# One AdaLN block, attention and top-2 experts, on eight cores: the second norm folded into weights and biases, expert columns on ScalarE, new orders on five queues

**Profiler page.** How to read it: one execution, slowest core, us unless ns; L and a number is a source line. 1 busy time by engine, 2 the same in 40 slices (tenths; PEclk the granted TensorE clock), 3 DMA queues, 4 the chain that set the end, 5 groups by cost and what they waited for, 6 DMA issues and landing times.

```text
span 101.3 us, 1665 instructions; the slowest of 8 cores (100.3 to 101.3 us)
## 1 busy us (share of the span) xinstructions
PE 92.1 (91%) x509; PEld 71.2 (70%) x509; DVE 80.7 (80%) x204; ACT 66.5 (66%) x150; POOL 64.7 (64%) x59
## 2 busy tenths in 40 slices
PE   4989984999999999999999999999999999996950
PEld 3753543889788778778789797887877877584420
DVE  0375899883798998999899995999868699785691
ACT  5134776578889999989969858973996963200110
POOL 3024069972939998993999999799989990002000
PEclk9999999579999999999999999999999999999997
DMA  1699950000000000000000000000000000000000
GB/s 23 109 301 284 343 226 3 0 0 0 0 6 3 0 0 0 0 0 6 0 0 0 3 0 6 0 0 0 0 3 0 6 0 0 0 3 26 0 0 26
DMA packets 2473, 3.49 MB, mean 34 GB/s; under 512 B 408, under 2 KB 1568, under 8 KB 2464
## 3 DMA queue, kind: packets, MB, share of 16 engines
q1 hardware_dynamic: 2320, 3.38, 11.1%
q10 hardware_dynamic: 144, 0.00, 0.1%
HBM read 3.25 MB, written 0.13 MB: 33 GB/s over the span
## 4 chain that ended last, share of the span: by engine, by line
PE 36%; DVE 24%; issue 15%; POOL 8%; DMA 7%; SPq 4%; ACT 3%; POOLq 1%; DVEq 0%; ACTq 0%
PE X L406 12%; DVE max_neg L713 8%; PE X L513 7%; DMA x_sb<-x_dram 7%; SPq L366 4%; PE X L449 4%; PE O L436 3%; PE O L441 3%; POOL P_low L971 3%; DVE P_low L824 2%; POOL we_g L1001 2%; POOL P L989 2%; PE X L504 2%; ACT P L584 2%; DVE oT L834 1%
## 5 line engine op out<-in xcount | busy, mean ns | idle before, releaser
L989 POOL TENSOR_TENSOR P<-P,recips 128x1024 f32<-128x1024 f32 (+4 forms) x23 | 34.7, 1524 | 5.5 <-DVE recips L819 5.4
L584 ACT ACTIVATE P<-X,max_neg 128x128 f32<-128x128 f32 (+7 forms) x32 | 23.6, 743 | 3.1 <-DVE max_neg L713 2.9
L713 DVE TENSOR_REDUCE max_neg<-X 128x1 f32<-128x640 f32 (+7 forms) x23 | 22.7, 987 | 3.2 <-PE X L416 1.7
L824 DVE TENSOR_TENSOR P_low<-X,P_high 128x512 fp32r<-128x512 f32 x30 | 20.2, 684 | 1.7 <-ACT P_high L653 1.5
L513 PE MATMUL X<-ident_sb,P 128*128 128x128 f32 x144 | 20.7, 275 | 0.4 <-ACT P L584 0.2
L653 ACT CAST P_high<-X 128x512 fp32r<-128x512 f32 x30 | 17.0, 588 | 5.3 <-PE X L513 4.2
L513 PEld LDWEIGHTS X<-ident_sb,P 128*128 128x128 f32 x144 | 16.1, 141 | 3.8 <-issue 1.6
L449 PE MATMUL X<-ones_r 128*128 128x512 f32 x43 | 15.4, 480 | 3.2 <-DVE q_rows L804 1.8
L436 PE MATMUL O<-P_high,values 128*128 128x512 f32 x35 | 15.9, 454 | 0.0
L406 PE MATMUL X<-k_high,q_parts 128*128 128x512 f32 (+3 forms) x48 | 15.0, 371 | 0.3 <-ACT P L584 0.2
L441 PE MATMUL O<-P_low,values 128*128 128x512 f32 x35 | 14.2, 406 | 0.0
(11 more groups left out here) (123 smaller groups left out, 141.3 us busy)
## 6 DMA issues: line engine op xcount, KB each, us to landing
x_sb<-x_dram SPq DMA_DIRECT2D x2, 256.0 KB, 6.0
wq_sb<-wq_dram SPq DMA_DIRECT2D x2, 256.0 KB, 5.7
wo_raw<-wo_dram SPq DMA_DIRECT2D x1, 512.0 KB, 8.0
we_raw<-expert_w_dram SPq DMA_DIRECT2D x1, 512.0 KB, 8.8
rope_k<-table_k_dram SPq DMA_DIRECT2D x2, 192.0 KB, 6.1
wmod_sb<-wmod_dram SPq DMA_DIRECT2D x1, 256.0 KB, 7.2
x_own<-x_own_dram SPq DMA_DIRECT2D x1, 128.0 KB, 3.4
wmod_first<-wmod_sa_dram SPq DMA_DIRECT2D x1, 128.0 KB, 3.8
```

The lines of the kernel that those rows point to most:

```text
L584: last = nc.scalar.activation(P[:, at, quad, 0:width], from_[:, base:base + width], ACT.Exp, bias=max_neg[:, at, quad:quad + 1], accum_out ...
L713: nc.vector.tensor_reduce(to, chunks, AX.X, ALU.max, negate=True).then_inc(max_ready, 1)
L824: nc.vector.tensor_tensor(P_low[n % RING][:], X[AT[turned][0]][:, 0:COLS], P_high[n % RING][:], ALU.subtract)\
L989: nc.gpsimd.tensor_tensor(P[:, at, q0:q1, 0:width], P[:, at, q0:q1, 0:width], recips[:, at, q0:q1].unsqueeze(2).to_broadcast([T, q1 - q0, ...
```

**Timings so far.**

| what | value |
|---|---|
| median of 3 runs | 103.18 us (102.53 to 104.76) |
| the profiled execution | 103.03 us, its span 101.3 us on core 3 |
| spans of the eight cores | 100.3 to 101.3 us, granted clock 0.977 (core 3) to 1.000 |
| busy, share of the span | PE 91%, DVE 80%, ACT 66%, POOL 64% |
| loads | 3.49 MB, nearly all in the first 15 us |

**Computes.**

```
x: (2, 1024, 128), 16 heads of 64, one key/value head, 8 experts, top 2
sa, ca, ga, sb, cb, gb = (silu(c) @ wmod) in six parts of 128; ga, gb pushed away from zero to +-0.25
h = layernorm(x) * (1 + ca) + sa
x = x + ga * (attention(h), causal, rotary, @ Wo)
h = layernorm(x) * (1 + cb) + sb
probs = softmax(h @ gate_w.T); comb = probs of the two largest, others 0
x = x + gb * sum over e of comb[e] * (h @ expert_w[e].T + expert_b[e])
```

**Modification.** The second norm. The old kernel normalizes x + attention and then multiplies by 1 + cb and adds sb. The new one passes x minus its mean, not divided by sigma and without sb, through the transpose, the router and the experts: a further column, the negative row sums of gated Wo over 128, is appended to Wo, so that wo/u gives the mean of the attention part as column 128 (means); x less its own mean is formed once (centre, on GpSimd); their sum is x2_centred. The logits are multiplied by 1/sigma and get sb @ gate_w.T (logit_shift), the weights of the experts are multiplied by 1/sigma (comb_rstd), and sb @ expert_w is added to the expert biases (eb_all). These two products are the new stage shifts on TensorE, eight products over a one-hot pattern that GpSimd prepares (picks).

The mix. ScalarE weighs four experts of tile 0 and three of tile 1 into SBUF (expert/u), and TensorE adds them into the bias's PSUM by products with the identity; VectorE sums the others.

The first norm. The shift is -mean (formed on VectorE with the statistics) times 1/sigma, on GpSimd. x, Wq and the key table lie in DRAM as two contiguous arrays each.

Orders. All four lists are new; seven pairs are split by GpSimd, not five; 37 warm-up products, not 43. The parts of the lists that matter stand in the diff, cut:

```diff
-UNSPLIT = {(0, 0)}
-SPLIT_BY_POOL = {(2, 0), (3, 2), (5, 2), (6, 6), (7, 1)}
+UNSPLIT = {(2, 0)}
+SPLIT_BY_POOL = {(2, 1), (3, 3), (4, 3), (6, 1), (6, 6), (7, 2), (7, 4)}
+ACT_EXPERTS = {0: 4, 1: 3}
...
+        warm/0/10@3 mod/0@0 warm/1/5@3 xT/2@0 warm/2/4@3 q/0/0@1 q/1/0@3 warm/3/1@2 q/0/1@2 warm/4/1@0 xT/0@0
+        qT/0/0@1 q/1/1@3 kv/0@0 warm/5/8@3 xT/1@2 kT/0@3 warm/6/1@1 qT/0/1@1 kv/1@2 scores/0/0@0 mod/1@3
+        scores/0/1@1 qT/1/0@2 scores/1/0@0 gates@3 scores/2/0@1 shifts@3 scores/2/1@0 kT/1@2 scores/3/0@1 turn/0/0@3
+        turn/1/0@2 scores/3/1@0 turn/1/1@3 pv/0/0 scores/4/0@1 pv/1/0 pv/1/1 turn/2/0@2 qT/1/1@0 turn/2/1@3
...
+        scores/6/0@0 pv/3/3 turn/4/2@2 pv/4/0 scores/6/1@1 turn/4/3@3 scores/6/2@0 pv/4/1 turn/4/4@3 turn/5/0@2
+        scores/6/3@1 pv/4/2 turn/5/1@3 pv/4/3 scores/7/0@0 turn/5/2@2 pv/4/4 turn/5/3@3 pv/5/0 scores/7/1@1 pv/5/1
+        turn/5/4@3 scores/7/2@0 pv/5/2 turn/5/5@2 turn/6/0@3 pv/5/3 scores/7/3@1 pv/5/4 turn/6/1@2 turn/6/2@0 pv/5/5
+        wo/0@2 pv/6/0 turn/6/3@0 turn/6/4@1 pv/6/1 pv/6/2 turn/6/5@3 turn/6/6@0 pv/6/3 pv/6/4 turn/7/0@2 turn/7/1@1
+        pv/6/5 turn/7/2@3 pv/6/6 turn/7/3@2 turn/7/4@0 pv/7/0 turn/7/5@1 turn/7/6@3 pv/7/1 pv/7/2 norm2T/0@2 pv/7/3
+        turn/7/7@0 pv/7/4 pv/7/5 pv/7/6 pv/7/7 router/0@0 warm/7/3@3 wo/1@1 expert/0@0 norm2T/1@2 combT/0@3
+        warm/8/1@1 router/1@2 expert/1@1 bias/0@3 combT/1@2 warm/9/3@2 bias/1@2""",
...
+        silu normed/2 hT/2 normed/0 mask qraw/1/0 hT/0 qhigh/0/0 qraw/1/1 normed/1 vhigh/0 hT/1 khigh/0 qhigh/0/1
+        kvraw/1 exp/0/0 exp/0/1 qhigh/1/0 gates exp/1/0 exp/2/0 khigh/1 exp/2/1 split/0/0 split/1/0 exp/3/0
...
+        means exp/6/0 split/4/2 split/4/3 exp/6/1 split/4/4 split/5/0 exp/6/2 split/5/1 exp/6/3 split/5/2 split/5/3
...
+        split/6/4 split/6/5 split/6/6 split/7/0 split/7/1 split/7/2 split/7/3 o/6 split/7/4 split/7/5 split/7/6
+        h2T/0 split/7/7 o/7/0 o/7/1 top/0 combT/0 expert/0 top/1 expert/1 combT/1""",
...
+        stats/2 silu mod/0 ident stats/0 qrope/0/0 qadd/0/0 stats/1 qrope/0/1 krope/0 qadd/0/1 kadd/0 qlow/0/0
+        vlow/0 klow/0 qlow/0/1 max/0/0 recip/0/0 max/0/1 mod/1 recip/0/1 max/1/0 max/2/0 qlow/1/0 shifts recip/1/0
+        recip/2/0 max/2/1 klow/1 max/3/0 plow/0/0 recip/2/1 plow/1/0 max/3/1 plow/1/1 max/4/0 recip/3/0 means o/0
...
+        recip/7/2 max/7/3 plow/6/0 recip/7/3 plow/6/2 wo/0 plow/6/3 res/0 plow/6/4 o/5 plow/6/5 plow/7/0 plow/7/1
+        plow/7/3 o/6 plow/7/5 plow/7/6 plow/7/7 o/7/0 o/7/1 top/0 weights/0 wo/1 res/1 h2T/1 top/1 weights/1 mix/0
+        mix/1""",
...
-        rstd/2 rstd/0 rstd/1 consts qrope/1/0 qrope/1/1 krope/1 norm/0/0 norm/0/1 norm/1/0 norm/2/0 vlow/1 norm/2/1
-        norm/3/0 norm/3/1 psplit/2/0 norm/4/0 norm/4/1 norm/4/2 norm/4/3 psplit/3/2 norm/5/0 norm/5/1 norm/5/2
-        norm/5/3 scale/0 norm/6/0 norm/6/1 psplit/5/2 norm/6/2 norm/6/3 rstd2/0 norm/7/0 norm/7/1 norm/7/2 norm/7/3
-        psplit/6/6 psplit/7/1 scale/1 rstd2/1""",
+        consts rstd/2 rstd/0 rstd/1 qrope/1/0 qrope/1/1 norm/0/0 picks krope/1 norm/0/1 centre norm/1/0 scale/0
+        norm/2/0 norm/2/1 norm/3/0 norm/3/1 psplit/2/1 norm/4/0 norm/4/1 norm/4/2 norm/4/3 psplit/3/3 norm/5/0
+        norm/5/1 norm/5/2 norm/5/3 vlow/1 psplit/4/3 norm/6/0 norm/6/1 norm/6/2 norm/6/3 norm/7/0 norm/7/1 norm/7/2
+        psplit/6/1 norm/7/3 rstd2/0 psplit/6/6 psplit/7/2 psplit/7/4 scale/1 rstd2/1""",
...
-                frees[n] += 1
+                frees[n] += stage[0] not in MIXED
...
-                "x0": lambda: (x_sb[:, in_blocks(0), :], x.rearrange("p (j d) -> p j d", d=DIM)[:, in_blocks(0)]),
+                "x0": lambda: (x_sb[:, in_blocks(0), :], x0.rearrange("p (j d) -> p j d", d=DIM)),
...
+                elif name == "shifts":
+                    pe.wait_ge(shifts_ready, 1)
+                    pe.wait_ge(loaded["we"], 16)
+                    to, filled = take(stage)
+                    for e in range(EXPERTS):
+                        nc.tensor.matmul(to[0:EXPERTS, 0:DIM], shift_picks[:, e, :], we_raw[:, e, :], start=(e == 0), stop=(e == EXPERTS - 1))
+                    nc.tensor.matmul(to[:, DIM:DIM + EXPERTS], mod_cols[:, SB:SB + 1].to_broadcast([DIM, T]), gate_sb, start=True, stop=True)\
+                        .then_inc(filled, 1)
...
-                    wait_taken(pe, ("wo", stage[1]))
+                    pe.wait_ge(x2_ready, stage[1] + 1)
...
+                    by_act = range(EXPERTS - ACT_EXPERTS[stage[1]], EXPERTS)
+                    last = nc.tensor.matmul(to[:, 0:DIM], combT[:, stage[1]], eb_g[:], start=True, stop=(len(by_act) == 0))
+                    for n, e in enumerate(by_act):
+                        pe.wait_ge(act_mixed[stage[1]], n + 1)
+                        last = nc.tensor.matmul(to[:, 0:DIM], ident_sb[:], y_act[:, stage[1], EXPERTS - 1 - e, :], start=False, stop=(e == EXPERTS - 1))
+                    last.then_inc(filled, 1)
...
+                elif name == "means":
+                    act.wait_ge(wo_summed, 1)
+                    nc.scalar.activation(wo_g[:, :, DIM], wo_sums[:], ACT.Identity, scale=-1.0 / DIM).then_inc(wo_means, 1)
...
+                    act.wait_ge(mix_weights, u + 1)
+                    for e in range(EXPERTS - ACT_EXPERTS[u], EXPERTS):
+                        from_ = wait_full(act, stage, e // 4 + 1)
+                        nc.scalar.activation(y_act[:, u, EXPERTS - 1 - e, :], from_[:, e * DIM:(e + 1) * DIM], ACT.Identity, scale=comb_rstd[:, u, e:e + 1])\
+                            .then_inc(act_mixed[u], 1)
...
+                    nc.vector.tensor_scalar(mean_neg[:, s, 0:n], mean_var[:, s, 0:n, 0], -1.0, None, ALU.mult)
                     nc.vector.tensor_scalar_add(var_eps[:, s, 0:n], mean_var[:, s, 0:n, 1], EPS).then_inc(stats_ready[s], 1)
-                elif name == "shift":
-                    s = stage[1]
-                    dve.wait_ge(rstd_ready[s], 1)
-                    n = TILES if s == OWN_ROWS else SLOTS
-                    nc.vector.scalar_tensor_tensor(out=shift[:, s, 0:n], in0=mean_var[:, s, 0:n, 0], scalar=-1.0, in1=rstd[:, s, 0:n],
-                                                   op0=ALU.mult, op1=ALU.mult).then_inc(shift_ready[s], 1)
...
+                elif name == "shifts":
+                    from_ = wait_full(dve, stage)
+                    dve.wait_ge(loaded["eb"], 16)
+                    nc.vector.tensor_tensor(eb_all[:], from_[0:EXPERTS, 0:DIM], eb_sb[:], ALU.add)
+                    nc.vector.tensor_copy(logit_shift[:], from_[:, DIM:DIM + EXPERTS]).then_inc(free_of(stage), 1)
+                elif name == "means":
+                    dve.wait_ge(wo_scaled, 1)
+                    nc.vector.tensor_reduce(wo_sums[:], wo_g[:, :, 0:DIM], AX.X, ALU.add).then_inc(wo_summed, 1)
...
-                    link(nc.vector.tensor_tensor(from_[:, 0:DIM], from_[:, 0:DIM], x_own[:, u, :], ALU.add))
-                    link(nc.vector.bn_stats(stats2[:], from_[:, 0:DIM]))
+                    if u == 0:
+                        dve.wait_ge(x_centred_ready, 1)
+                    else:
+                        wait_full(dve, ("norm2T", u - 1))
+                        dve.wait_ge(rstd2_ready, u)
+                    nc.vector.scalar_tensor_tensor(out=x2_centred[:], in0=from_[:, 0:DIM], scalar=from_[:, DIM:DIM + 1], in1=x_centred[:, u, :],
+                                                   op0=ALU.add, op1=ALU.add).then_inc(x2_ready, 1)
+                    dve.wait_ge(x2_ready, u + 1)
+                    link(nc.vector.bn_stats(stats2[:], x2_centred[:]))
                     link(nc.vector.bn_aggr(mean_var2[:], stats2[:]))
                     nc.vector.tensor_scalar_add(var_eps2[:], mean_var2[:, 1:2], EPS).then_inc(stats2_ready, 1)
-                    nc.vector.tensor_copy(x_own[:, u, :], from_[:, 0:DIM])
-                elif name == "normed2":
+                elif name == "res":
                     u = stage[1]
-                    dve.wait_ge(rstd2_ready, u + 1)
-                    if u >= 1:
-                        wait_full(dve, ("norm2T", u - 1))
-                    nc.vector.tensor_scalar(normed2[:], X[AT["wo", u][0]][:, 0:DIM], mean_var2[:, 0:1], rstd2[:], ALU.subtract, ALU.mult)\
-                        .then_inc(free_of(("wo", u)), 1)
+                    nc.vector.tensor_tensor(x_own[:, u, :], X[AT["wo", u][0]][:, 0:DIM], x_own[:, u, :], ALU.add).then_inc(free_of(("wo", u)), 1)
...
-                    nc.vector.tensor_reduce(neg_top[:], from_, AX.X, ALU.max, negate=True)
-                    nc.vector.tensor_copy(logits[:], from_).then_inc(free_of(("router", u)), 1)
+                    if u == 0:
+                        wait_taken(dve, ("shifts",))
+                    dve.wait_ge(rstd2_ready, u + 1)
+                    nc.vector.scalar_tensor_tensor(out=logits[:], in0=from_, scalar=rstd2[:, u:u + 1], in1=logit_shift[:],
+                                                   op0=ALU.mult, op1=ALU.add).then_inc(free_of(("router", u)), 1)
```

(37 more changed lines are left out.)

158 lines of the change are left out of this document (65 added, 93 removed).

**Forecast.** It saw three regimes: a start on one chain of small steps, a middle handed round four engines, an end chained on VectorE. Span 101.3 - 2.5 - 0.95 = 97.85; forecast 99.6 us, range 97.6 to 103.2.

**After the run.** Faster: a run takes 3.0% less time than it did.

The changed kernel takes 100.14 us (median of 4 runs, 99.77 to 101.94; forecast 99.6), the kernel before 103.97 us beside it (4 runs, 102.53 to 111.39). Some executions of either kernel are slower for a reason outside of it, as the one of 111.39 us, and all ratios here leave them out, while the medians keep them. The ratio is 0.970, 95% interval 0.963 to 0.976: 3% faster. The profiled execution took 100.09 us, with a span of 98.3 us on core 3.

What follows compares the result with a forecast made beforehand.

Steps and rivals of the forecast that it cites:

- Start, -1.5: Up to the start of scores/3/0: shifts moved to GpSimd and a new order gain 1.5 us, between 0.5 and 2.5.
- The loads: At the start: contiguous loads bring the same bytes in the same 2 KB rows; 0, within 0.4 us either way.
- The norm's shift on TensorE, covered: Near 25 to 28 us: 2.1 us of products replace 4 warm-ups, covered while VectorE's maxima set the pace.
- The uncovered bound of 1.1 to 2.1: Second norm's shift products on TensorE, near 25 to 28 us: without cover they cost 1.1 to 2.1 us.
- VectorE even, GpSimd at no cost: VectorE's added and lost work balance; GpSimd's 2.5 us more before norm/7/3 fits in 5.4 us of waits, costed at 0.
- Middle on TensorE, -0.5 by work and -0.5 by stalls: From scores/3/0 to the last product: -0.5 us by work leaving, and -0.5 (0 to -2.5) of 3.9 us between.
- End, -0.95: From the last attention product to the end, store included: 14.45 us against 15.4.
- What is late next is VectorE itself: Behind the last product: VectorE's mix ends last, at 12.45 us, with bias/1 there at 11.3.
- More stalls go: Rival, middle: 2.5 us of stalls go instead of 0.5, time 97.6 us; chance 0.10.
- The blocked queue: Rival, middle: GpSimd's splits wait for late turns and hold up ready multiplies, four times 1.74 us, time 106.6; chance 0.09.
- the first rival: GpSimd becomes the bound before norm/7/3: 2 us lost, last product at 85.4, time 101.6 us; chance 0.18.
- The clock held at the end: Rival, end: with 7 of 14 warm-ups left TensorE falls to 1.2 GHz, time 102.6 us; chance 0.06.

Runs made afterwards that it cites:

- the nine kernels with the same start: Nine follow-up kernels that keep the changed kernel's start; their median first exponentials come at 21.54 to 21.93 us, against 21.47 in the changed kernel.

**Why the prediction was right, and where not.**

- **Start, -1.5.** Right in size, and in its main cause, with the shift at the forecast price. scores/3/0 begins 1.44 us sooner on core 3, the first scores 1.59; by the nine kernels with the same start the gain is nearer 1.4 at scores/3/0 (medians 28.80 to 29.20 against 30.47). The loads were costed at 0 within 0.4 us and are worth about 0.6.
- **The norm's shift on TensorE, covered.** Right (0.1 us). The uncovered bound of 1.1 to 2.1 didn't come, but taking the products away cost 1.4 us on half of the cores, through the clock.
- **VectorE even, GpSimd at no cost.** VectorE has 47.43 us of work from scores/3/0 to the last product and had 49.20, so "even" was 1.8 us off to the good side. GpSimd's own forecast held: norm/7/3 ended at 73.97 (forecast by 74.5), with no wait of TensorE for it. The early places of scale/0 and of the sum were costed at about 0, rightly, and are worth something: in late places scale/0 costs 1.7 and the sum 1.0. The two further splits had a price on GpSimd alone; that they take two P_low (1.4 us) from VectorE and give PSUM buffers back sooner stands in no term. In lists written for seven, five cost 3.9. None of these can be added to the -0.46 below, as each is measured in an order built around it; they show how little room the other places leave.
- **Middle on TensorE, -0.5 by work and -0.5 by stalls.** This is the term that was mis-sized. From scores/3/0 to the last product the gain is 0.46 and not 1.0, which puts the last product at 84.0 and not 83.4. It is about what the work that left explains (-0.5). Of the stalls almost nothing went: the prediction found 3.9 us between the stretch and its sum of work and took 0.5 of them, but TensorE's record shows 0.30 us of idle time there before and 0.20 after. A sum of durations that falls short of a stretch is not yet idle time; the column of busy time would have said so. As ends of matmuls are modelled, short waits can hide in the busy rows, so what the 3.9 us are stays open. The stretch before 41 us the prediction didn't look at; ScalarE is on the path there, with VectorE and TensorE close.
- **End, -0.95.** Right as a sum (-1.0) by two errors that cancel: VectorE's own work was 0.65 us shorter than walked (11.80 against 12.45), and bias/1 came at 11.9 and not 11.3. Without the warm-ups it ends at 11.03, so warm/9/3 seems to be missing in its walk. "What is late next is VectorE itself" failed there; TensorE was, by 0.56 us. That the sum came out is luck in part.
- **The rivals.** GpSimd became no bound: its waits for reciprocals fell from 5.5 to 1.6 us, and TensorE never waited for it from the first exponential on. "More stalls go" couldn't come, with 0.30 us on record. The blocked queue wasn't seen: ahead of norm/7/3 GpSimd waited once for a split's copy, for 0.2 us. With scale/0 late a split did come late and cost 1.7 us, but GpSimd had no idle time ahead of it; there it was the bound, as in the first rival. The clock held at the end (1.00), also without any of the 7 warm-ups. The Trainium skill (TensorE: Matmul & The Clock Gate, Part 4) holds that transposes don't count for the clock as products do; behind the last product, where both alternate, these runs kept 1.00.

**What to carry to other kernels.**

Where four engines hand work round, cost a moved operation by who runs next on the queue that it joins and by which buffer it holds, not by its duration: two operations of 0.69 us put back on VectorE cost 3.9 here, as TensorE waited for the buffers that they read, and the same 0.6 us copy cost 0.5 in one place and 0.15 in another. Before you count on stalls to go, look for them as idle time on record, and not as what a sum of durations leaves over. Split the time at points where cores agree, and compare part by part; where they don't agree, as at the start here, one execution is not enough. And before a warm-up product is kept or dropped, look at what waits behind it: seven cost 0.53 us and held no clock, while eight useful products in a gap were holding it on four cores of eight.
